# A twelve-block decoder on one core: the turn of the probabilities ahead of the projections in six attentions, and a ternary first layer in three bf16 parts

## The chip, the cores and the metric

One core of a Trainium2 chip runs the whole program in one launch. The metric is the device time of a run in microseconds; less is better. Five engines have a queue each and work in it in order: TensorE (PE in the profile; its weight loads are PEld), VectorE (DVE), ScalarE (ACT), GpSimd (POOL) and SyncE (SP), which starts most of the DMAs. They meet only at semaphores.

## The reference, cut to what matters

The input is 16 sequences of 128 rows of 256 numbers, with a context of the same shape. Twelve residual sublayers follow each other, x = x + f(layernorm(x)). The change touches seven of their parts:

- `l0x`, `l1a`, `l2fa`, `l3x`: attention with 16 heads of 16 columns (`l0x` and `l3x` over the context; `l1a` causal; `l0x` with a key mask; `l3x` with a time bias and four key heads; `l2fa` with no mask).
- `l2a`: causal attention, 16 heads of 64 columns. `l2x`: attention over the context, 8 heads of 64, with a mask of supports.
- `l0f`: a feed-forward layer with ternary weights. W/mean(|W|) is rounded to -1, 0 or 1; h = gelu(x W_fc), normalised over its 1024 columns, then times the ternary W_proj.

```
scores = einsum('bhqd,bhkd->bhqk', q, k) * scale (+ mask or bias)
o      = einsum('bhqk,bhkd->bhqd', softmax(scores), v) @ Wo
```

## The kernel before

**Attention.** A step t is 128 queries of one batch and eight heads. With 16 heads there are T = 32 steps, a batch taking two; with `l2x`'s eight heads there are 16. A group is two batches: four steps, in `l2x` two; there are eight groups. All of it is f32. Step t goes through a pipeline of the engines:

- PE, `score(t)`: the mask goes first into two PSUM banks as a bf16 matmul (not in `l2a`, `l2fa`, `l3x`), then the scores of eight heads in tiles of 64 rows.
- DVE, `row_max(t, 0)` and `row_max(t, 1)`: the row maxima of four heads each, in `l2a` and `l3x` with the bias added.
- ACT, `exps(t, 0)` and `exps(t, 1)`: eight exponentials; some of them also give the row sum.
- DVE in step t+1: row sums and their reciprocal. POOL: the multiplication by it (L994).
- PE, `turn`, in step t+TURN (3 where heads have 16 columns, else 2): eight transposes into the banks probsT[0] and probsT[1]. DVE copies the first out (L937), ACT the second (L1096); both then signal `copied`.
- PE, `values`, in step t+VALUES (TURN+1): the product with v, in column tiles of 32 or 64 (L717, L722). ACT copies it out (L1079).

Between these lie the projections of the next group: c (the context turned, four transposes, L621), y (the rows turned, L616), m (a mask, `l2x`), k, q, v, and o, the output projection of a finished batch (L648). The table `at[(t, sec)]` places them in three places of a step, sec 0, 1 and 2. All share two PSUM banks, `proj`: projection number m uses bank m % 2 and waits (`emptied`) until number m-2 has been copied out by the engine that `by_scalar` names. c and y are ACT's. Small k is DVE's in `l0x`, `l1a` and `l2fa`: eight instructions that spread it over the heads (L809).

Where the projections lie, by step of a group (the order within a place counts):

| | first | second | third | fourth |
|---|---|---|---|---|
| l0x | c at 0; o at 1; y at 2 | k at 1 | o, q at 1 | v at 0 |
| l3x | c at 0; o, y at 2 | k at 1 (by ACT) | q at 1; o at 2 | v at 0 |
| l1a, l2fa | y at 0; o at 1 | k at 0 | q at 0; o at 1 | v at 0 |
| l2x | c, y at 0; o, m at 1; two k at 2 | q at 0; o, q, v at 1; v at 2 | | |
| l2a | one of twelve k, q, v at every place, o at 1 of every second step, y at 2 of the fourth | | | |

The order of PE's queue in a step is score, [values, if `adjacent`], at 0, turn, at 1, [values, if not], at 2. `adjacent` holds for `l2a` and `l0x`. ACT does exps(t, 0), [copy of values], the copies of at 0, exps(t, 1), the copy of probsT[1], the copies of at 1, [copy of values], those of at 2. DVE does both row maxima, the sums of t-1, the copies of at 0, the copy of probsT[0], and those of at 1 and 2; in `l2a` (`between`) the copies of at 0 lie between the two row maxima. The order is written out by hand. The semaphores only say what must be over.

**Ternary feed-forward** (`ternary_ffn_block`). Rounds of 512 rows (four blocks j of 128). `first_layer(g, j)` multiplies the turned rows of block j (f32) with fcT, the turned ternary weights, in two halves of 512 columns with two matmuls each; ACT's gelu and DVE's `hidden_sums` follow. In round t PE does first_layer(t, 0..3) with turn_hidden of round t-1 in it, turns the rows of round t+1 behind j = 2, then does second_layer of t-1. The turned rows of a round are copied out of two banks by DVE (L3119) and ACT (L3201); the first round's come ready from the block before, in `chip.head`.

## Time and profile before

| what | us |
|---|---|
| median of 3 runs | 2851.52 (2845.75 to 2853.3) |
| the profiled execution | 2852.58 |
| its span, first to last instruction | 2850.7 |
| PE busy in it | 2524.3 |
| DVE busy | 1729.2 |
| ACT busy | 1257.8 |
| POOL busy | 856.2 |

Busy is the time in which at least one instruction of the engine runs; PE's ends are modelled, so that a busy PE can still have small gaps. The granted clock of PE was 0.949 of full speed on average. An f32 matmul leaves two records in the trace, a bf16 matmul or a transpose one. In the span l0x's scores run from 255.5 to 407.8 us, l0f's first layers from 435.9 to 537.0, l1a's scores from 582.6 to 737.8, l2a's from 1198.0 to 1487.1, l2x's from 1524.9 to 1690.4, l2fa's from 1721.5 to 1864.8, l3x's from 2268.8 to 2416.1.

### The profile page before, as it was taken

What the parts mean: (1) busy time and instruction counts of PE and PEld (TensorE: products, weight loads), DVE (VectorE), ACT (ScalarE), POOL (GpSimd) and SP (SyncE); (2) the same over time, 40 slices, a digit from 0 to 9 for tenths busy, and PEclk for the clock granted to TensorE, in tenths of its full rate; (3) what the DMA queues carried; (4) which work ended last, traced back from release to release, by engine and by line L of the source; (5) the groups of instructions that cost most, each with busy time, mean ns of one, the idle gap of its engine ahead of it and who ended that gap; (6) DMA issues with size and microseconds to landing.
All of it is one profiled execution on the core that took longest, in us unless ns stands there. A gap on an engine that the chain in (4) does not pass through costs nothing. (4 is left out here: it accounts for less than half of the span.)

```text
span 2850.7 us, 49404 instructions
## 1 busy us (share of the span) xinstructions
PE 2524.3 (89%) x16337; PEld 1828.8 (64%) x16337; DVE 1729.2 (61%) x4957; ACT 1257.8 (44%) x3451; POOL 856.2 (30%) x687
## 2 busy tenths in 40 slices
PE   4998989989799889599998998969969899969997
PEld 2666765766544356477776776748956576449996
DVE  7875986588766644355564567973345588344443
ACT  2333664256455323444443445734432488324342
POOL 4533540045431044122221226631110044132222
PEclk8999999999899899799999999979989999989999
DMA  9001000000300333200001002051130300531110
GB/s 321 15 0 51 14 2 18 1 16 1 84 11 1 58 94 116 96 1 1 1 1 47 18 1 75 2 207 35 39 90 1 87 19 2 192 121 50 53 51 27
DMA packets 155271, 144.08 MB, mean 51 GB/s; under 512 B 62024, under 2 KB 139982, under 8 KB 154640
## 3 DMA queue, kind: packets, MB, share of 16 engines
q1 hardware_dynamic: 142880, 112.17, 13.6%
q0 software_dynamic: 10560, 27.19, 2.8%
q8 instruction: 137, 2.24, 0.3%
q10 hardware_dynamic: 1584, 1.57, 0.2%
q14 instruction: 110, 0.90, 0.1%
HBM read 99.70 MB, written 43.02 MB: 50 GB/s over the span
## 5 line engine op out<-in xcount | busy, mean ns | idle before, releaser
L994 POOL TENSOR_TENSOR room<-room 128x1024 f32<-128x1024 f32 x144 | 273.9, 1902 | 408.7 <-DVE room L927 408.5
L1473 PE MATMUL l3f_out<-room,Y 128*128 x624 | 141.1, 379 | 0.0
L921 DVE TENSOR_REDUCE room<-room 128x8 f32<-128x1024 f32 (+1 forms) x144 | 139.9, 972 | 1.0 <-ACT room L1072 0.8
L3645 DVE SCALAR_TENSOR_TENSOR room<-l1x_v,room 128x512 f32<-128x512 f32 x128 | 86.8, 685 | 65.5 <-ACT room L3791 65.2
L994 POOL TENSOR_TENSOR room<-room,Y 128x1024 f32<-128x1024 f32 x32 | 60.7, 1896 | 215.3 <-DVE Y L927 215.3
L1473 PEld LDWEIGHTS l3f_out<-room,Y 128*128 128x128 f32 x624 | 115.6, 190 | 14.2
L1070 ACT ACTIVATE room<-l2a_scores,Y 128x128 f32<-128x128 f32 x256 | 73.4, 375 | 96.6 <-DVE Y L901 96.6
L3791 ACT ACTIVATE room<-l1x_u 128x512 f32<-128x512 f32 x128 | 76.0, 598 | 76.0 <-PE l1x_v L3460 75.7
L1070 ACT ACTIVATE room<-l0x_scores,room 128x128 f32<-128x128 f32 x256 | 74.0, 390 | 55.0 <-DVE room L904 55.0
L1070 ACT ACTIVATE room<-l1a_scores,room 128x128 f32<-128x128 f32 x256 | 71.6, 387 | 59.4 <-DVE room L904 59.4
L626 PE MATMUL l2a_proj<-room 128*128 128x256 f32 x384 | 90.7, 384 | 0.0
L955 POOL MEMSET room<- 128x3072 f32 (+1 forms) x4 | 9.4, 2338 | 269.9 <-POOLq L144 269.9
L1775 DVE SCALAR_TENSOR_TENSOR Y<-Y,vecs 128x256 f32<-128x256 f32 x39 | 18.9, 485 | 116.6 <-DMA Y<-out,l3f_dest 116.6
L901 DVE CUSTOM_DVE_ANT_0 l2a_scores<-l2a_scores,causal 128x128 f32<-128x128 f32 x256 | 65.7, 323 | 33.0 <-PE l2a_scores L688 32.9
L1473 PE MATMUL l2fm_out<-room,Y 128*128 x368 | 83.1, 379 | 0.0
L1866 ACT COPY l3f_yn<-room 128x2048 f32 x39 | 74.5, 1911 | 16.4 <-DMA sorted_rows<-l3f_yn,l3f_place_i 16.0
L1463 PEld LDWEIGHTS l3f_hidden<-Y,l3f_yn 128*128 128x128 f32 x640 | 75.5, 196 | 5.8 <-DVE Y L1728 5.3
L1463 PE MATMUL l3f_hidden<-Y,l3f_yn 128*128 128x128 f32 x640 | 77.8, 281 | 1.2 <-DVE Y L1728 1.1
L626 PEld LDWEIGHTS l2a_proj<-room 128*128 128x128 f32 x384 | 70.5, 190 | 11.5 <-issue 3.1
L1911 POOL DMA_INDIRECT out<-Y,l3f_dest x39 | 39.1, 1002 | 127.5 <-DVE Y L1775 127.5
L1463 PEld LDWEIGHTS l3f_hiddenT<-Y,l3f_yn 128*128 128x128 f32 x608 | 69.7, 192 | 6.4 <-DVE Y L1728 5.8
L1473 PEld LDWEIGHTS l2fm_out<-room,Y 128*128 128x128 f32 x368 | 68.2, 190 | 8.4
(878 smaller groups left out, 6939.5 us busy)
## 6 DMA issues: line engine op xcount, KB each, us to landing
sorted_rows<-head SPq DMA_DIRECT2D x1, 16640.0 KB, 57.2
room<-in_L_ffn_w SPq DMA_DIRECT2D x16, 1024.0 KB, 13.3
room<-in_L_ffn_W SPq DMA_DIRECT2D x16, 1024.0 KB, 12.5
room<-in_ctx SPq DMA_DIRECT2D x32, 256.0 KB, 3.1
Y<-sorted_rows SPq DMA_DIRECT2D x62, 130.0 KB, 2.1
room<-sorted_rows SPq DMA_DIRECT2D x39, 130.0 KB, 2.1
room<-results SPq DMA_DIRECT2D x8, 512.0 KB, 7.4
room<-in_L_ffn_routed_w SPq DMA_DIRECT2D x4, 512.0 KB
```

Of the source, the lines that this page charges most:

```text
L626: mm = pe.matmul(bank[:, (c - i) * PT:(c - i + 1) * PT], w.v[kind][:, kc, c * P:(c + 1) * P], (y_of(g) if kind == "q" else c_of(g))[:, kc, ...
L901: op = dve.tensor_tensor_reduce(out=bank[:, i, :], in0=bank[:, i, :], in1=addend, scale=-1.0, scalar=FMAX, op0=ALU.add, op1=ALU.min, accum ...
L921: dve.tensor_reduce(rsum[:, u % 2, 0:SUMMED], p[:, u % (TURN + 1), 0:SUMMED, :], AX.X, ALU.add)
L994: pool.tensor_tensor(p[:, u % (TURN + 1), :, :], p[:, u % (TURN + 1), :, :], rinv[:, u % (TURN + 1), :].unsqueeze(2).to_broadcast([P, HEAD ...
L1070: op = act.activation(p[:, t % (TURN + 1), h, :], bank[:, i * P:(i + 1) * P], ACT.Exp, bias=nmx[:, t % 2, h:h + 1], scale=sign)
L1463: mm = pe.matmul(hidden[n % 2][a][:, q * P:(q + 1) * P], stage[:, n % 2, kc * F + f * P:kc * F + (f + 1) * P], rowsT[:, n % 2, kc, :], sta ...
L1473: mm = pe.matmul(obank[n % 2][:, 0:D], hT[:, n % 2, f, :], chip.room[:, bass.ds(at + (SLOT // 2 + f * D), D)], start=(f == 0), stop=(f == ...
L1775: op = dve.scalar_tensor_tensor(out=result[:, n % 2, :], in0=result[:, n % 2, :], scalar=gate[:, n % 2, 0:1], in1=so_far, op0=ALU.mult, op ...
L1866: act.copy(stage[:, n % 2, :], chip.room[:, bass.ds(at, KC * F)]).then_inc(staged, 1)
L1911: pool.indirect_dma_start(final_rows, bass.IndirectOffsetOnAxis(dest[:, n % DESTS:n % DESTS + 1], 0), result[:, n % 2, :], None, bounds_ch ...
L3645: dve.scalar_tensor_tensor(out=W[:, k % 2, p, :], in0=v_bank[n % 2][:, :], scalar=0.0, in1=W[:, k % 2, p, :], op0=ALU.max, op1=ALU.min).th ...
L3791: act.activation(W[:, k % 2, p, :], u_bank[n % 2][:, :], ACT.Relu).then_inc(u_ready, 1)
```

## The change

In all six attentions the turn of the probabilities moves ahead of the projections, and values stand right behind the scores: PE's order becomes score(t), values(t-VALUES), turn(t-TURN), at 0, at 1, at 2. DVE copies probsT[0] right behind the row maxima, ahead of the sums. ACT does the copies of at 0 behind the copy of probsT[1]. `between` ends for `l2a`.

In the ternary feed-forward fcT is bf16 (its values -1, 0 and 1 are exact), and the turned rows are split into three bf16 parts that add up to them: the first is the row rounded, the second the rest rounded, the third what then is left. ACT makes the first and the second, DVE the two subtractions and with the second of them the third. The first layer is three bf16 matmuls in place of each f32 one. For a round beyond the first, ACT and DVE start at j = 2 and end at j = 3 of the round before.

```diff
@@ attention_block
+    turn_first = t_ in ("l1a", "l2fa", "l3x", "l0x", "l2a", "l2x")
     added = plan.mask == "timebias" or t_ in ("l2a",)
-    between = added and not small and not ctxsrc
-    adjacent = t_ in ("l2a", "l0x")
+    between = added and not small and not turn_first
+    adjacent = turn_first or t_ in ("l2a", "l0x")
@@ tensor queue, one step
                     if adjacent and 0 <= t - VALUES < T:
                         values(t - VALUES)
+                    if turn_first and 0 <= t - TURN < T:
+                        turn(t - TURN)
                     for x in at[(t, 0)]:
                         project(x)
-                    if 0 <= t - TURN < T:
+                    if not turn_first and 0 <= t - TURN < T:
                         turn(t - TURN)
@@ vector queue, one step: after both row maxima, ahead of the row sums
+                    if turn_first and 0 <= t - TURN < T:
+                        copy_turned(t - TURN)
...
-                        if sec == 0 and 0 <= t - TURN < T:
-                            u = t - TURN
-                            dve.wait_ge(probsT_ready, 2 * u + 1)
-                            dve.tensor_copy(pT[:, u % 2, 0:UNIT, :], ...).then_inc(copied[0], 1)
+                        if sec == 0 and not turn_first and 0 <= t - TURN < T:
+                            copy_turned(t - TURN)
@@ scalar queue, one step
                     for x in at[(t, 0)]:
-                        if by_scalar(x[1]):
+                        if by_scalar(x[1]) and not turn_first:
                             empty(x)
                     if t < T:
                         exps(t, 1)
...
-                    for x in at[(t, 1)]:
+                    for x in (at[(t, 0)] if turn_first else []) + at[(t, 1)]:
                         if by_scalar(x[1]):
                             empty(x)
@@ ternary_ffn_block
-        fcT = sb("fcT", [P, KC, F])
+        fcT = half_sb("fcT", [P, KC, F])
-        yT = sb("yT", [P, 2, KC, TG])
+        yp = half_sb("yp", [P, 2, PARTS, KC * TG]).rearrange("p a n (c t) -> p a n c t", c=KC)
+        yr = sb("yr", [P, KC, TG])
...
                 def first_layer(g, j):
-                    if j == 0 and g >= first_turned:
-                        for kc in range(KC):
-                            wait_emptied(pe, ("y", g, kc))
+                    if j == 0:
+                        pe.wait_ge(y_split, KC * (g + 1))
...
-                        for kc in range(KC):
-                            mm = pe.matmul(hbank[c][:, :], y_of(g)[:, kc, j * P:(j + 1) * P], fcT[:, kc, c * 512:(c + 1) * 512],
-                                           start=(kc == 0), stop=(kc == KC - 1))
+                        for part in range(PARTS):
+                            for kc in range(KC):
+                                mm = pe.matmul(hbank[c][:, :], yp[:, g % 2, part, kc, j * P:(j + 1) * P], fcT[:, kc, c * 512:(c + 1) * 512],
+                                               start=(part == 0 and kc == 0), stop=(part == PARTS - 1 and kc == KC - 1))
@@ vector queue of it
+                def rest_of_y(g):
+                    for kc in range(KC):
+                        if g < first_turned:
+                            dve.tensor_copy(yp[:, 0, 0, kc, :], chip.head[:, kc, :])
+                            dve.drain()
+                            dve.tensor_tensor(yr[:, kc, :], chip.head[:, kc, :], yp[:, 0, 0, kc, :], ALU.subtract).then_inc(y_rest, 1)
+                        else:
+                            dve.wait_ge(y_first, KC * (g - first_turned) + kc + 1)
+                            dve.tensor_tensor(yr[:, kc, :], bank[kc][:, :], yp[:, g % 2, 0, kc, :], ALU.subtract).then_inc(emptied[kc], 1)
+                def last_of_y(g):
+                    for kc in range(KC):
+                        dve.wait_ge(y_second, KC * g + kc + 1)
+                        dve.tensor_tensor(yp[:, g % 2, 2, kc, :], yr[:, kc, :], yp[:, g % 2, 1, kc, :], ALU.subtract).then_inc(y_split, 1)
...
                 w.wait(dve)
+                rest_of_y(0)
                 threshold(0)
...
+                last_of_y(0)
...
                         if j == 2 and a + 1 < NG:
-                            empty_y(a + 1)
+                            rest_of_y(a + 1)
                             if a + 2 < NG:
                                 normalise(a + 2)
+                        if j == 3 and a + 1 < NG:
+                            last_of_y(a + 1)
@@ scalar queue of it
+                def first_of_y(g):
+                    for kc in range(KC):
+                        wait_filled(act, ("y", g, kc))
+                        act.copy(yp[:, g % 2, 0, kc, :], bank[kc][:, :]).then_inc(y_first, 1)
+                def second_of_y(g):
+                    for kc in range(KC):
...
+                        act.copy(yp[:, g % 2, 1, kc, :], yr[:, kc, :]).then_inc(y_second, 1)
...
+                second_of_y(0)
                 for q in (0, 2, 1, 3):
                     if place[("fc", 0, q)][0] % 2 == 1:
                         copy_fc(act, q)
...
                     for j in range(GR):
+                        if j == 3 and a + 1 < NG:
+                            second_of_y(a + 1)
                         if a < NG:
                             gelu(a, j)
...
                         if j == 2 and a + 1 < NG:
-                            empty_y(a + 1)
+                            first_of_y(a + 1)
```

## Rows read from the trace of the kernel before

**Rows 1.** Busy time in windows: two batches' steps in l1a, l2fa, l3x, l0x, l2x, l2a; l0f.
```profile
core 0: us, PE busy (x) PEld busy (x) DVE busy (x) ACT busy (x) POOL busy (x), PEclk, DMA share, GB/s
654.98:675.61 20.63, 20.48 (x172) 14.35 (x173) 18.75 (x37) 12.72 (x43) 10.86 (x7) 1.00 0.00 1
1772.60:1791.08 18.48, 18.33 (x164) 13.90 (x165) 16.62 (x37) 14.21 (x60) 12.90 (x9) 1.00 0.01 3
2321.50:2340.50 19.00, 18.19 (x168) 13.61 (x168) 15.84 (x87) 17.01 (x69) 9.63 (x6) 1.00 0.06 15
358.10:378.50 20.40, 20.39 (x178) 15.01 (x177) 19.05 (x39) 13.00 (x45) 10.86 (x7) 1.00 0.01 2
1593.60:1617.20 23.60, 22.75 (x152) 17.15 (x152) 13.71 (x33) 10.04 (x29) 5.83 (x4) 1.00 0.06 17
1389.80:1430.60 40.80, 40.80 (x277) 32.06 (x276) 22.48 (x90) 18.26 (x53) 10.86 (x7) 1.00 0.00 1
436.00:560.00 124.00, 119.99 (x505) 81.96 (x505) 74.37 (x153) 44.30 (x65) 0.00 (x0) 0.99 0.00 1
```

**Rows 2.** Timeline of l0x, PE and ACT, a group's first step: start, duration, engine, line.
```profile
355.39 0.64 PE L717 MATMUL l0x_out<-room 128*32 128x128 f32 x16
355.96 0.66 PE L621 MATMUL l0x_proj<-ident,room 128*128 128x128 f32 x4
356.21 1.14 ACT L1070 ACTIVATE room<-l0x_scores,room 128x128 f32<-128x128 f32 x4 [1.56 <-DVE room L904]
356.45 1.04 PE L699 MATMUL l0x_probsT<-ident,room 128*128 128x128 f32 x8
...
357.33 1.03 PE L648 MATMUL l0x_proj<-room 128*128 128x256 f32 x4
357.38 0.62 ACT L1020 COPY room<-l0x_proj 128x512 f32<-128x512 f32 x1
357.85 1.19 ACT L1070 ACTIVATE room<-l0x_scores,room 128x128 f32<-128x128 f32 x4
...
358.19 0.60 PE L616 MATMUL l0x_proj<-ident,room 128*128 128x128 f32 x4
```

**Rows 3.** Timeline of l3x: a wait of PE, and ACT in a group's first step.
```profile
2343.86 1.10 PE L634 MATMUL l3x_proj<-room 128*128 128x64 f32 x8 [0.56 <-ACT room L1041]
...
2348.65 1.14 ACT L1070 ACTIVATE room<-l3x_scores,room 128x128 f32<-128x128 f32 x4 [0.97 <-DVE room L901]
...
2350.13 0.41 ACT L1072 ACTIVATE room<-l3x_scores,room 128x128 f32<-128x128 f32 x1
...
2351.52 0.64 ACT L1096 COPY room<-l3x_probsT 128x512 f32<-128x512 f32 x1
```

**Rows 4.** Timeline of l2x, a group's first step; its scores end at 1590.83.
```profile
1591.96 1.14 ACT L1070 ACTIVATE room<-l2x_scores,room 128x128 f32<-128x128 f32 x4 [3.87 <-DVE room L907]
...
1593.63 1.99 PE L648 MATMUL l2x_proj<-room 128*128 128x256 f32 x8 [0.84 <-ACT room L1020]
```

**Rows 5.** Timeline of l2fa, DVE and ACT: key expansion and the row maximum behind it.
```profile
1805.18 3.65 DVE L809 TENSOR_SCALAR room<-l2fa_proj,vecs,block_of 128x256 f32<-128x256 f32 x8
...
1809.35 1.27 DVE L904 TENSOR_REDUCE room<-l2fa_scores 128x4 f32<-128x512 f32 x2
...
1810.06 1.14 ACT L1070 ACTIVATE room<-l2fa_scores,room 128x128 f32<-128x128 f32 x4 [3.02 <-DVE room L904]
```

**Rows 6.** Groups by line and shape on PE, l0f's first layer and l0x's masks.
```profile
L3025 PE MATMUL l0f_hidden<-room 128*128 128x512 f32 x96 | 43.0, 592 | 0.0
L675 PE MATMUL l0x_scores<-l0x_mask_b,ident_b 128*128 128x512 bf16 x64 | 19.1, 380 | 6.8 <-ACT room L1070 4.6 <-DVE room L809 2.2
```

**Rows 7.** Timeline of l0f's first round: VectorE's copy of rows, PE's longest wait.
```profile
449.86 0.69 DVE L3119 COPY room<-l0f_bank 128x512 f32<-128x512 f32 x1 [2.14 <-PE l0f_bank L2995]
...
459.74 1.97 PE L3033 MATMUL l0f_bank<-ident,room 128*128 128x128 f32 x16 [2.61 <-DVE room L3135]
```

**Rows 8.** Windows around a wait in l3x and around l0f's; granted clock third from the end.
```profile
2284.00:2289.00 5.00, 4.85 (x26) 4.06 (x26) 3.54 (x23) 4.46 (x22) 2.28 (x2) 0.61 0.00 0
457.00:463.00 6.00, 3.39 (x21) 2.54 (x21) 5.19 (x8) 3.36 (x5) 0.00 (x0) 1.00 0.01 3
```

23 lines of the change are left out of this document (11 added, 12 removed).

## The prediction, made before the changed kernel ran

> **What bounds the kernel now.** I read the busy times of each stage first, then the timeline of one repeating stretch of every attention, then the groups by line and shape for single durations. Over whole groups of two batches TensorE (PE) is busy 20.48 of 20.63 us in l1a, 18.33 of 18.48 in l2fa, 18.19 of 19.00 in l3x, 20.39 of 20.40 in l0x, 22.75 of 23.60 in l2x and 40.80 of 40.80 in l2a; in the ternary feed-forward (l0f) 120 of 124 [rows 1]. VectorE is close behind in l0x (19.05) and l1a (18.75), ScalarE in l3x (17.01). So PE's queue sets the pace, and the reader has to ask two things: which waits inside it go, and which new ones come when its work is put in another order. The chain of waits that ended last lies in the last stage, which is not touched.
>
> A step t of the small attentions is: scores, values of t-4, turn of t-3 and up to three projections at the places sec 0, 1, 2. Projections share two PSUM banks: number m may start only when number m-2 is copied out.
>
> **Price of one step.** I put zero at the end of the scores. From the starts in l0x: values 0.57 (355.39 to 355.96), four transposes of c 0.45 to 0.49, turn 0.88 (0.93 right behind values), the output projection o 0.86 [rows 2]. ScalarE starts its first four exponentials at +0.82 and is on its next instruction 1.02 later; a copy of a 512-column bank takes 0.62, and its follower starts 0.47 after it [rows 2].
>
> **Part 1, less switching (gain).** Scores use 64-row tiles, values 32-column tiles (l2a, l2x: 64). In l1a and l2x, which have a mask matmul ahead of the scores, the new order has three changes of tile mode a step where there were four. Comparing l1a's step with l0x's, which already has scores and values adjacent, one change is worth about 0.14 us. l2fa and l3x have no mask matmul and keep three; there, as in l2a and l0x, only 0.05 a step is left. Some waits go too: in l2fa and l1a 0.3 us a group, where the turn waited for the copy that VectorE made behind the key expansion; in l3x 0.56 for the value projection's bank [rows 3] and as much spread over two other places; in l2x 0.84 ahead of o [rows 4].
>
> **Part 2, the context copy comes late (loss).** In l0x, l3x and l2x ScalarE now copies the sec-0 bank (the turned context, c) only behind the second exponentials and the copy of probsT. In the first step of a group l0x projects c, o, y in this order, so y has c's bank. PE would be at y at 0.57+0.93+0.44+0.86 = +2.8. ScalarE: second exponentials from +1.99 (the copy of c stood there, 357.38), probsT copy from +3.0, c from +3.47, done +4.08, seen by PE 0.06 later: +4.14. Stall 1.33 us. Before, the copy ended at 358.00 and y began at 358.19 [rows 2]: no wait. Five groups have c, o and y: +6.7, less 0.3 from part 1: **l0x +6.4**.
>
> l3x has the same order of banks, later exponentials (start 2348.65, +1.23 after the scores) and dearer ones: four with sums take 1.39 (2350.13 to 2351.52) [rows 3]. c is free at 1.23+1.02+0.16+1.38+0.46+0.60+0.06 = +4.91 against a PE at +2.81: stall 2.1. PE's own work is 17.6 a group (19.0 less 1.2 of waits and 0.2 of switching), with ScalarE's 17.01 busy us beside it [rows 1]; in two other steps values, now right behind the scores, wait 0.1 and 0.6 for the last probsT copy. 17.6+2.1+0.1+0.6 = 20.4: +1.4 in five groups, **l3x +7** (one group without o gains 0.3).
>
> In l2x c, y, o stand in this order and o has c's bank. Exponentials start at +1.13 (1591.96) [rows 4]; then copy of values 0.51, exponentials 1.0, the padding's exponential 0.19, probsT 0.46, c 0.60: +4.98, against a PE at +2.83. Stall 2.15 in place of 1.0. The first key projection then waits 0.45 for o's bank, as values no longer lie between them. With 0.2 to 0.3 back from part 1 the group grows by 1.1; five such groups, 1.5 and 1.2 in the two groups of the start: **l2x +8**.
>
> **Part 3, values wait behind the key expansion.** In l1a and l2fa k stands at sec 0 of the second step. It now starts at +1.5 instead of 0, so VectorE's eight instructions (3.65 us) run from +3.43 to +7.06. The row maximum of the next step starts behind them; exponentials follow 0.71 later (1809.35 to 1810.06) [rows 5]. l2fa's next scores need them: 7.06+0.71+1.14+0.06 = +8.97 against a PE at +8.58 (a step of 4.39, then 0.57+0.93, q 1.73, o 0.96), stall 0.39. The values behind these need the probsT copy: 7.77+1.02+0.15+1.38+0.65+0.06 = +11.03 against +10.04, stall 0.99. The group costs 18.0 (18.48 less 0.3 of waits and 0.2 of switching) +1.4 = 19.4: +0.9, six groups: **l2fa +5.5**. In l1a the steps are longer (mask matmul, 0.53) and the exponentials cheaper (no sums): stall 0.2, the group comes to 20.63-0.3-0.57+0.2 = 19.95: **l1a -4.4** over six to seven groups. VectorE's issue time of 19.4 just fits. l2a: VectorE's row maxima are no longer split by a projection; the sec-0 bank is free at +5.1, PE wants it at +5.4: no stall, 0.05 x 31 = **l2a -1.4**. Behind the last scores of l1a, l2fa, l3x and l2x one copy of values leaves the chain, 0.3 each: **-1**. DMAs, GpSimd's order and the weights are unchanged; GpSimd has one or two steps of slack.
>
> **Part 4, l0f.** A 512-column f32 matmul is two records, spaced 0.43 us: twelve runs of eight take 43.0, so 3.58 each, and (3.58-0.59)/7 = 0.43. A bf16 one of the same size is a single record: 32 pairs take 19.1, so 0.60 a pair, less 0.38 for one leaves 0.21 to 0.22 [rows 6]. First layer per 128 rows: 8 x 0.43 = 3.44 becomes 12 x 0.213 = 2.56, gain 0.87; sixteen times is 13.8. But not all of it counts. Added on VectorE per 512 rows: four subtractions of about 0.65 in place of one copy of 0.69 [rows 7]; on ScalarE four copies of 0.59 in place of one. In the first round nothing lies between first layers: the pieces of rows 512 to 1023 are ready at about 453.4, so PE waits some 3 us, and again for the normalised rows, which VectorE finishes at about 458.6; the turn that began at 459.74 behind a 2.61 us wait [rows 7] begins only 1.1 earlier. From there eleven first layers count: 9.6. Together 10.7, less 1.7 for a fall of the clock after two such waits: **l0f -9**. Bounds: -13.8 (all counts) and +3 (the new VectorE work, 4 x 0.65 x 3 groups, all on the path and the first layer no gain beyond it). At the start the split of the head lies beside ScalarE's 1.9 us of magnitudes; uncovered it would cost 2.5.
>
> The Trainium skill, TensorE: Matmul & The Clock Gate, Back-to-back issue gap, gives about 131 ns as the sustained spacing of 512-column matmuls; by that twelve would take 1.57 us and l0f would gain 11 more. The row here has 0.21, and I go by the row.
>
> **Sum.** 6.4+7+8+5.5-4.4-1.4-1-9 = +11.1. Waits of 2 us can halve PE's clock: behind such a one in l3x the granted clock was 0.61 over 5 us, so the lower of its levels (1.2 GHz against 2.4) for most of them [rows 8]: 5 x 0.39 = 1.95, some of it in waits, so about 1.7 lost. I add one or two of these, 2 us. On the profiled execution's 2852.6 (span 2850.7 and 1.9 around it) this gives 2865.7; its median of runs is 1.1 lower, so **2865 us**.
>
> **Rivals.**
> (a) Faster: the banks come free in time and PE runs through. It decides at one point: c copied out by +2.8 in l0x and l3x, o's bank in l2x likewise. For it: ScalarE is busy only 13.0 of 20.4 us in l0x and 10.0 of 23.6 in l2x [rows 1], and PE is the bound. Against it: the instructions stand in one queue, and their starts leave no gap before +3.5. Then part 1 is pure gain: l1a 5, l2fa 3, l3x 8, l2x 8, l2a 1.4, l0f 12: about 2814.
> (b) Same: the new waits cost half of what I sum (13 instead of 27 us), against gains of 16: 2849. For it: part 3's lateness rests on steps of 0.1 us.
> (c) Slower still: each of the ten stalls of 2.1 us in l3x and l2x drops the clock. 10 x 1.7 less what I counted: 2880. For it the first of [rows 8]; against it the second, where the clock stayed at 1.00 around l0f's wait of 2.61. The Trainium skill names the pattern on the same page, HAM oscillation — how this bites in real kernels: short bursts between waits keep the clock low again and again. By it (c) would hold; the trace is divided.
>
> **Chances.** Forecast 0.50, (a) 0.15, (b) 0.23, (c) 0.12. What this kernel's runs can tell from no change is 0.3%, 8.6 us. Faster: (a) and a little of (b), 0.20; same: the rest of (b) and the low side of the forecast, 0.24; slower 0.56. The likeliest case alone is 2857 to 2873. The range takes in (b), (c) and the edge of (a), where only the c stalls are missing: 2838 to 2882.
>
> **What would show it.** In l0x, the transposes of y (L616) idle 1.3 us before them on ScalarE's copy of c; in l3x 2.1; in l2x 2.1 before o. In l2fa, values wait about 1 us on ScalarE's probsT copy once a group. Groups: l0x 21.7, l1a 19.95, l2a 40.6, l2fa 19.4, l3x 20.4, l2x 24.7 us. In l0f first layers of 2.56 us, later rounds 3.5 us shorter, and two waits in the first round. I am wrong if y starts without a wait: then (a).

## The result, and the profile after

The changed kernel takes **2890.55 us** (median of 4 runs, 2883.74 to 2892.86), the kernel before, beside it on the same chip, 2848.64 (4 runs, 2845.37 to 2853.3). The ratio is 1.0137, its 95% interval 1.0119 to 1.0155: the medians lie 41.9 us apart. The forecast was 2865 within 2838 to 2882: the direction was right, the size was not, and the time lies outside the range. The profiled execution has a span of 2889.3 us, 38.6 above before.

The first view is the busy time by stretch, one whole group of two batches for each attention, and for l0f the stretch that answers to the one of before. The columns are those of [rows 1]. In order: l1a, l2fa, l3x, l0x, l2x (two groups, one behind the other), l2a, l0f.

```profile
core 0: us, PE busy (x) PEld busy (x) DVE busy (x) ACT busy (x) POOL busy (x), PEclk, DMA share, GB/s
667.48:687.39 19.91, 19.86 (x175) 14.49 (x173) 18.83 (x37) 12.48 (x44) 10.85 (x7) 1.00 0.01 2
1806.88:1826.42 19.54, 18.21 (x166) 13.81 (x165) 17.00 (x37) 14.14 (x61) 12.93 (x9) 1.00 0.00 1
2387.85:2408.46 20.61, 17.97 (x168) 13.79 (x169) 16.04 (x86) 17.10 (x67) 9.66 (x7) 1.00 0.00 1
343.62:365.40 21.78, 20.57 (x177) 14.85 (x177) 19.14 (x38) 13.06 (x44) 10.87 (x8) 1.00 0.02 4
1607.16:1633.38 26.22, 24.13 (x155) 18.28 (x153) 13.19 (x33) 9.82 (x29) 5.83 (x4) 0.93 0.05 16
1633.38:1658.24 24.86, 22.56 (x154) 17.22 (x153) 13.18 (x33) 9.82 (x29) 5.83 (x4) 1.00 0.06 17
1353.57:1394.16 40.59, 40.59 (x277) 32.06 (x276) 22.18 (x90) 17.95 (x53) 10.85 (x7) 1.00 0.00 1
446.00:562.00 116.00, 108.02 (x570) 77.03 (x568) 79.24 (x163) 48.76 (x75) 0.00 (x0) 0.98 0.00 1
```

Beside [rows 1] the reader sees three things. In l1a and l2a, PE is busy nearly all the time before and after, and the group became shorter (20.63 to 19.91, 40.80 to 40.59) by fewer busy us (20.48 to 19.86 in l1a), not by fewer waits. In l0x PE had no idle time (20.39 of 20.40) and now has 1.2 us a group; in l2fa 1.3 instead of 0.15; in l3x 2.6 instead of 0.8: the group grew by new idle time, not by work. And in l2x the length goes by turns, 26.2 and 24.9, with a granted clock of 0.93 in the longer one.

The second view is the list of all waits of PE: what it waited for, us in total, times, longest.

```profile
engine line waited for: us in total, times, longest us
PE l2x_proj L649 <- ACT room L1027: 10.0, 5, 2.0
PE l3x_proj L617 <- ACT room L1027: 7.3, 5, 1.5
PE l0x_proj L617 <- ACT room L1027: 6.0, 5, 1.2
PE l2fa_out L718 <- issue: 8.1, 9, 0.9
PE l3x_out L718 <- issue: 6.0, 9, 0.9
```

L1027 is ScalarE's copy of the turned context, the bank that part 2 of the prediction is about: three attentions, five waits in each. Before, that copy (L1020 there) is in the same list for l2x alone (4.2 us in 5 waits, 0.8 the longest, ahead of o; [rows 4] is one of them). L718 is the small values' matmul behind the scores, where part 3 expects the wait for the probabilities' copy.

The third view is the timeline of l0x at the start of a group, as [rows 2] of before. The columns are start, duration, engine, line, what it does, and in brackets the idle time ahead of it.

```profile
342.44 0.65 ACT L1103 COPY room<-l0x_probsT 128x512 f32<-128x512 f32 x1
342.90 0.67 ACT L1027 COPY room<-l0x_proj 128x512 f32<-128x512 f32 x1
343.62 0.65 PE L617 MATMUL l0x_proj<-ident,room 128*128 128x128 f32 x4 [1.21 <-ACT room L1027]
```

In [rows 2] ScalarE's copy of c stands between the two sets of exponentials and y's transposes start with no wait. Here c's copy stands behind probsT's copy, ends at 343.57, and y starts 0.05 later.

Where the 38.6 us come from, by stage (from the stage's first matmul to that of the next) and within an attention by part: the stretch from the first to the last scores, and the tail from the last scores to the stage's last matmul. The last two rows are stages that the change doesn't touch.

| stage | after less before | stretch of the scores | tail | forecast |
|---|---|---|---|---|
| l0x | +10.1 | +9.0 | +1.5 | +6.4 |
| l3x | +9.0 | +9.0 | +0.2 | +7 |
| l2x | +14.6 | +14.1 | +0.5 | +8 |
| l2fa | +9.5 | +7.5 | +2.4 | +5.5 |
| l1a | -1.7 | -3.2 | +0.8 | -4.4 |
| l2a | +3.7 | +0.3 | +3.2 | -1.4 |
| l0f | -8.1 | | | -9 |
| l1x (not touched) | +3.3 | | | 0 |
| all others (not touched) | -1.9 | | | 0 |

The code of l1x is the same in all kernels of this case, yet its length in their fourteen traces runs from 219.0 to 227.7 us, and the granted clock goes with it (0.96 over 220.4 us in e1, 0.91 over 227.5 in this one). The runs can't show that its 3.3 us are an effect of the change.

### The profile page after: what moved, and what is told of

The parts are those of the page before. It is cut to its first block and busy times, and to the rows that moved or that the text cites. A ratio compares the mean times of both kernels' runs of the same rounds, so it can differ in the third digit from the quotient of the medians.

```text
span 2889.3 us, 49559 instructions
## 1 busy us (share of the span) xinstructions
PE 2516.9 (87%) x16401; PEld 1832.6 (63%) x16401; DVE 1743.8 (60%) x4972; ACT 1258.4 (44%) x3462; POOL 856.9 (30%) x687
## 5 line engine op out<-in xcount | busy, mean ns | idle before, releaser
L1001 POOL TENSOR_TENSOR room<-room 128x1024 f32<-128x1024 f32 x144 | 273.9, 1902 | 457.7 <-DVE room L936 457.7
L1001 POOL TENSOR_TENSOR room<-room,Y 128x1024 f32<-128x1024 f32 x32 | 60.7, 1896 | 217.3 <-DVE Y L936 217.3
L1480 PEld LDWEIGHTS l3f_out<-room,Y 128*128 128x128 f32 x624 | 115.6, 190 | 14.1
L1782 DVE SCALAR_TENSOR_TENSOR Y<-Y,vecs 128x256 f32<-128x256 f32 x39 | 18.9, 484 | 112.8 <-DMA Y<-out,l3f_dest 112.7
L908 DVE CUSTOM_DVE_ANT_0 l3x_scores<-l3x_scores,room 128x128 f32<-128x128 f32 x256 | 65.0, 325 | 22.4 <-PE l3x_scores L682 22.1
```

Source lines behind the costliest of these rows:

```text
L908: op = dve.tensor_tensor_reduce(out=bank[:, i, :], in0=bank[:, i, :], in1=addend, scale=-1.0, scalar=FMAX, op0=ALU.add, op1=ALU.min, accum ...
L1001: pool.tensor_tensor(p[:, u % (TURN + 1), :, :], p[:, u % (TURN + 1), :, :], rinv[:, u % (TURN + 1), :].unsqueeze(2).to_broadcast([P, HEAD ...
L1480: mm = pe.matmul(obank[n % 2][:, 0:D], hT[:, n % 2, f, :], chip.room[:, bass.ds(at + (SLOT // 2 + f * D), D)], start=(f == 0), stop=(f == ...
L1782: op = dve.scalar_tensor_tensor(out=result[:, n % 2, :], in0=result[:, n % 2, :], scalar=gate[:, n % 2, 0:1], in1=so_far, op0=ALU.mult, op ...
```

## The experiments

Each kernel is the changed one with the edit shown. Times stand beside runs of the kernel before on the same chip (medians 2849.7 to 2851.0). Where there was only one timed run, the stages of its trace are what is read; steady groups of one and the same code agree between traces within 0.05 us but for one here and there, tails and first groups do so only where the clock does.

**e1, the ternary block alone**

```diff
-    turn_first = t_ in ("l1a", "l2fa", "l3x", "l0x", "l2a", "l2x")
+    turn_first = t_ in ()
```

> The changed ternary feed-forward alone; all six attentions as before. My theory (each stage's time is its own and the loss lies in the attentions): l0f's TensorE stretch stays at 134.6 us as in the changed kernel, against 142.7 before, so 2841 to 2845 us against 2849 to 2852, 0.3% faster. Rival (moving a stage in time also changes its neighbours, as l1x's 3.3 us longer stretch without any edit could mean): l1x is 223.8 us here too and the gain is 4 to 5 us. If l1x is back at 220.6, its 3.3 us were chance or came from the attentions ahead of it.

2848.89 us (10 runs), ratio 0.9985, interval 0.9970 to 0.9999. l0f takes 138.5 us against 144.9 before, and the steady groups of the attentions have before's lengths. So l0f is a gain: 6.4 us in this stage (8.1 in the changed kernel; 136.5 to 138.5 us over the traces with this code). In the whole it is 0.15% by the ratio, 4.3 us, and 2.1 us between the medians, hardly above what can be measured, and the median missed the 2841 to 2845 that were expected. Why the whole shows less than the stage isn't settled; l1x alone, untouched, varies by as much, and is at 220.4 us here, so that nothing ties its 3.3 us to l0f.

**e2, the attentions alone** (the function ternary_ffn_block as before)

> The changed attentions alone; the ternary feed-forward as before. My theory: about 46 to 48 us slower than the kernel before (39 of the whole change plus 8 that l0f gave back), 2896 to 2899 us; by stage l0x +10, l1a -2, l2a +4, l2x +14, l2fa +10, l3x +9. Rival (the two parts disturb each other): the sum of this run's and the other run's changes differs from the whole change by more than 5 us.

2892.25 us (4 runs), ratio 1.0143, 1.0113 to 1.0174: below the expected 2896 to 2899. The two medians' differences, -2.1 and +41.3, make the whole change's within 3 us, so the parts don't disturb each other by more. The whole loss sits in the attentions' new order, and the stages show the same lengths as in the changed kernel within 0.8 us, but for l0x (7.3 above before instead of 10.1, the difference lying ahead of its second group, where the clock is 1.00 here and 0.83 in the changed kernel) and l1a (+0.3 instead of -1.7, the tail).

**e3, the context copy between the exponentials again**

```diff
-                        if by_scalar(x[1]) and not turn_first:
+                        if by_scalar(x[1]) and (not turn_first or x[1][0] == "c"):
...
-                    for x in (at[(t, 0)] if turn_first else []) + at[(t, 1)]:
+                    for x in ([x for x in at[(t, 0)] if x[1][0] != "c"] if turn_first else []) + at[(t, 1)]:
```

> The changed kernel, with one part of ScalarE's order undone: the copy of the turned context (c) stands again between the first and the second four exponentials; all else as changed. If the late copy makes the new wait (my step for l0x, l3x and l2x): in l0x y no longer waits and a group takes 20.4 us (was 21.77); in l3x the wait ahead of y (1.7) goes, group 18.9 to 19.6 (was 20.61); in l2x o waits 0.4 to 0.5 in place of 2.17, no fall of the clock in steady groups, group 22.9 to 23.2 (was 24.87 and 26.21 by turns). l0x 7, l3x 6 to 8, l2x 10 to 14 us less, 2862 to 2866 in all. Rival (values right behind the scores, or TensorE's new order, make the loss whatever ScalarE does): groups stay within 0.3 us of the changed kernel's. l1a, l2a, l2fa have no c and stay as they are under both.

2868.11 us (1 run), span 2866.3: 23 of the 38.6 us are gone by the place of this one copy, 2 us fewer than expected. Groups: l0x 21.77 to 20.38, l3x 20.61 to 19.1, l2x 24.86 and 26.21 to 23.48 (before: 20.40, 18.97, 23.58). l2x's group in this kernel:

```profile
1605.00:1628.50 23.50, 22.56 (x154) 17.20 (x153) 13.96 (x33) 9.84 (x28) 5.83 (x4) 1.00 0.06 18
```

From l2x's third group on, every group is at full clock again. The late copy is the cause of the stalls of 1.2 to 2.0 us in the steady groups of all three, and of the falls of the clock in l2x with them. In l3x the values' waits stay (0.53, 0.21 and 0.54 us in a group).

Not all of l2x came back: its stage still takes 204.7 us against 201.2, and nearly all of that lies in its second group. Only c was moved; y's copy (L1023) still stands behind the second exponentials, and in that group the key projections wait for it:

```profile
1554.02 6.66 PE L627 MATMUL l2x_proj<-room 128*128 128x256 f32 x16 [2.23 <-ACT room L1023]
```

Before, the same place had a wait of 0.53 us. The sixteen records take 3.7 us at full clock, 6.66 here, and the group has 24.0 us instead of 20.5. y's early copy was not tried.

**e4, VectorE's copy of the turned probabilities behind the reciprocal**

```diff
-                    if turn_first and 0 <= t - TURN < T:
-                        copy_turned(t - TURN)
                     if 0 <= t - 1 < T:
...
+                    if turn_first and 0 <= t - TURN < T:
+                        copy_turned(t - TURN)
```

> The changed kernel with one part of VectorE's order undone: its copy of the turned probabilities stands behind the row sums and the reciprocal of step t-1, not ahead of them. Theory, made from the tails of the changed kernel: with few projections left the turn waits for GpSimd, the copy for the turn, the sums of the next step for the copy, and GpSimd for these; l2a's tail (last scores to last matmul) goes from 25.2 back to 22 us, l2fa's from 17.4 to 15, l0x's from 17.3 to 15.8, l1a's from 17.2 to 16.4, about 8 us less in all, while steady groups (l1a 19.91, l2fa 19.54, l0x 21.77) stay within 0.1 to 0.2 us. Rival (the tails are longer because values now stand ahead of the turn in TensorE's queue): tails stay as they are. Second rival: the late copy makes the steady groups of l1a and l2fa longer by 0.3 us or more, as values wait for it.

2892.58 us (1 run). l2a's tail goes from 25.22 to 22.06, before's 22.05. l2x's goes from 20.44 to 19.07, below before's 19.92. Those of l2fa, l0x and l1a move by 0.1 to 0.3 only, where 0.8 to 2.4 were expected. So l2a's tail is explained, these are not, and the whole time shows nothing of the 4 us: in one run, other stages have grown by as much. PE's waits in l2a's tail, first in the changed kernel, then here:

```profile
1501.79 1.09 PE L723 MATMUL l2a_out<-room 128*64 128x128 f32 x16 [0.72 <-DVE room L898]
1504.79 1.97 PE L700 MATMUL l2a_probsT<-ident,room 128*128 128x128 f32 x8 [1.91 <-POOL room L1001]
```

```profile
1502.97 1.09 PE L723 MATMUL l2a_out<-room 128*64 128x128 f32 x16 [1.18 <-DVE room L898]
1504.39 1.09 PE L700 MATMUL l2a_probsT<-ident,room 128*128 128x128 f32 x8 [0.32 <-POOL room L1001]
```

It was a ring: the turn waits for the probabilities that GpSimd scales (L1001), GpSimd for VectorE's reciprocal, and the reciprocal stood behind a copy (L898) that waits for the turn before. While scores follow, the steps are long enough to hide it. At the end it costs 1.6 us of waiting, and the next turn takes 1.97 us instead of 1.09, at the lower clock.

**e8, the turn ahead of the values at the end**

```diff
+                    ending = t >= T - 1 and t_ in ("l2fa", "l1a", "l2x", "l3x")
+                    if ending and 0 <= t - TURN < T:
+                        turn(t - TURN)
                     if adjacent and 0 <= t - VALUES < T:
                         values(t - VALUES)
-                    if turn_first and 0 <= t - TURN < T:
+                    if turn_first and not ending and 0 <= t - TURN < T:
                         turn(t - TURN)
```

> The changed kernel, but from the last step with scores on the turn stands ahead of the values in l2fa, l1a, l2x and l3x, as it did before the change. Theory (the tail is longer because the turn now waits in PE's queue behind values that wait for the probsT copy behind the last exponentials): l2fa's tail from the last scores to the stage's last matmul 17.4 -> 15.0 to 15.5, l1a 17.2 -> about 15.5. Rival (the tail's length is the clock's, which falls after the last step's wait, or the late copies on ScalarE): all tails unchanged within 0.5. Steady groups unchanged.

2888.55 us (1 run). l2fa's tail 17.38 to 15.73, l1a's 17.20 to 16.49, l2x's 20.44 to 20.88. l3x's is 17.61 instead of 19.28, but that tail was 17.9 to 18.1 in three other traces with its code unchanged, so it tells nothing. l2fa at the end, in the changed kernel and here:

```profile
1899.36 0.65 PE L718 MATMUL l2fa_out<-room 128*32 128x128 f32 x16 [2.77 <-ACT room L1103]
```

```profile
1899.76 0.63 PE L700 MATMUL l2fa_probsT<-ident,room 128*128 128x128 f32 x4 [0.65 <-DVE room L901]
1901.69 0.66 PE L700 MATMUL l2fa_probsT<-ident,room 128*128 128x128 f32 x4 [1.30 <-ACT room L1106]
```

The values' wait for ScalarE's copy, which stands behind eight exponentials, held the turn behind them in PE's queue. With the turn ahead of them it is done in that time. The theory holds for l2fa (1.65 of 2.4 us) and in part for l1a (0.7 where 1.7 was expected), and has no hold on l2x. With the wait of 2.77 gone, the granted clock over l2fa's tail is 1.00 again, as before the change; in the changed kernel it is 0.90.

**e9, the values at the end of the step again**

```diff
-    adjacent = turn_first or t_ in ("l2a", "l0x")
+    adjacent = t_ in ("l2a", "l0x")
```

> The changed kernel with the values back at the end of the step in l1a, l2fa, l2x and l3x (l0x and l2a had them behind the scores already); the turn still stands ahead of all projections and ScalarE still copies the sec-0 bank late. It parts the two moves of the change. Theory (two separate prices: the late context copy, which stays, and the values' wait for probsT, which goes; and a gain from fewer changes of tile mode, which goes): l2fa group 19.55 -> 18.6 to 18.9 (only the scores' 0.48 is left), l3x 20.61 -> 19.9 to 20.3, l2x about 25, l1a 19.91 -> 20.4 to 20.7; l2fa's tail back at 15. Rival (the turn's place is what costs, through the key expansion): l2fa stays above 19.3.

2895.76 us (1 run). l2fa's group 19.55 to 18.63 and its tail to 14.95, as expected: 0.9 us of its 1.07 a group came from the values' place. l1a's tail stayed at 17.23. Its group went from 19.91 to 20.15: what the values beside the scores save there is 0.24 a group of four steps, 0.06 a step, all told (the price of a change of tile mode by itself is not measured by it); the rest of l1a's gain (20.62 to 20.15) comes from the turn's place. l3x missed its 19.9 to 20.3 and stayed at 20.57: most of the values' waits are gone, but PE is busy for 18.52 us a group in place of 17.97, and y's wait for c grew from 1.53 to 1.66. And l2x missed its expectation (about 25): 27.49 in every steady group. In it o waits 2.55 us for c's bank, where it waited 2.00, and runs at the lower clock each time:

```profile
1637.89 3.02 PE L649 MATMUL l2x_proj<-room 128*128 128x256 f32 x8 [2.55 <-ACT room L1027]
```

o itself takes 1.89 us at full clock (e11 has it without a wait) and 3.02 here.

**e10, key projection ahead of the turn (l2fa), last turn behind its projection (l0x)**

```diff
+                    ahead = [x for x in at[(t, 0)] if t_ == "l2fa" and x[1][0] == "k"]
+                    for x in ahead:
+                        project(x)
+                    ending = t_ == "l0x" and t >= T - 1
-                    if turn_first and 0 <= t - TURN < T:
+                    if turn_first and not ending and 0 <= t - TURN < T:
                         turn(t - TURN)
...
```

> The changed kernel with two edits in two stages. In l2fa the key projection alone stands ahead of the turn again (values stay behind the scores); in l0x, from the last step with scores on, the turn stands behind the sec-0 projection again. l2fa, theory (two prices there: the turn ahead of k makes the key expansion 0.9 us later, which is the scores' wait of 0.48 and a part of the values' 1.11): group 19.55 -> 18.9 to 19.1. Rival (only the values' place costs): 19.5. l0x, theory (the tail is 1.5 to 4 us longer than before because the clock falls there, 0.79 to 0.83 against 0.99, and it falls because the order of the last projections was changed): tail 17.3 -> 15.8, clock 0.99. Rival (the fall comes from something else in the stage): tail stays above 17.

2901.94 us (1 run). Both theories fell. l2fa's group became longer, 20.95. The waits of VectorE over that group:

```profile
engine line waited for: us in total, times, longest us
DVE room L903 <- PE l2fa_probsT L700: 2.4, 2, 2.1
```

L903 is the copy of the turned probabilities, and it stands ahead of the key expansion (L817). With k ahead of the turn the copy waits 2.1 us for the turn, and the expansion waits behind it, its input long there. In l0x the tail stayed at 17.27: the place of the turn among its last projections isn't what holds it.

**e11, that and the values last, c between the exponentials** (with the edits of e3, and of e10 in l2fa)

```diff
-    adjacent = turn_first or t_ in ("l2a", "l0x")
+    adjacent = t_ in ("l2a", "l0x")
```

> Only the turn's place is left of the change in l1a, l2fa, l2x and l3x: values stand last in the step as before, ScalarE copies the context bank between the exponentials, and in l2fa the key projection stands ahead of the turn. Theory: nothing is left that costs; l2fa 18.3 to 18.5 (before 18.48), l3x 18.9 to 19.1, l2x 23.5 to 23.9, l1a 20.15 as with the values last alone; l2fa's tail 15.0. That puts the values' new place at 0.2 us a group to the good in l1a (19.91 against 20.15) and at 0.5 or more to the bad in l2fa. Rival (the turn's place costs by itself, too): l2fa above 18.6, l3x and l2x 0.5 above before.

2875.93 us (1 run). l2fa 20.48, presumably for the same reason, as VectorE's order is that of e10. l2x 24.97, so the values last are worse there than behind the scores (23.48 in e3): not foreseen and not followed up. l3x came out better than before: 18.67 against 18.97, its tail 16.15 against 19.13, the stage 182.0 against 186.4. The tail's part goes with the clock, 1.00 here against 0.82: with before's code it was 17.54 to 19.14 in three traces, at 0.90 and 0.82.

```profile
2326.00:2344.67 18.67, 18.26 (x168) 13.75 (x169) 15.40 (x83) 17.40 (x70) 10.09 (x7) 1.00 0.06 16
```

PE is busy 18.26 of 18.67 us: with c back between the exponentials and the values last, the turn's early place is a gain of 0.3 us a group in l3x.

**e13, key projection ahead of the turn and VectorE's copy behind the expansion (l2fa)** (PE's order there as in e10)

```diff
-                    if turn_first and 0 <= t - TURN < T:
+                    if turn_first and not (t_ == "l2fa") and 0 <= t - TURN < T:
                         copy_turned(t - TURN)
...
-                        if sec == 0 and not turn_first and 0 <= t - TURN < T:
+                        if sec == 0 and (not turn_first or t_ == "l2fa") and 0 <= t - TURN < T:
                             copy_turned(t - TURN)
```

> The changed kernel, but in l2fa both the key projection stands ahead of the turn (PE) and VectorE's copy of the turned probabilities behind the key expansion, as before the change; the values stay behind the scores. Theory (key projection, key expansion, turn and copy are one chain over two queues: with the key projection alone moved, VectorE's copy stood ahead of the expansion and waited 2.1 us for the turn, group 20.95; moved together, only the values' place is left as a price): 18.8 to 19.1. Rival (the key projection's place itself is bad with values behind the scores, whatever VectorE does): above 19.6.

2909.66 us (1 run). The theory fell again, and by more: groups of 21.28 and 22.96 by turns. The waits over two groups:

```profile
engine line waited for: us in total, times, longest us
PE l2fa_out L718 <- DVE room L902: 5.8, 4, 2.5
DVE Y L863 <- PE l2fa_proj L649: 6.1, 4, 3.4
```

Now the values, directly behind the scores, wait up to 2.5 us for VectorE's copy (L902), which stands behind the expansion, and from the third group on the clock falls by turns behind that wait (0.93 over the longer group). So in l2fa the three moves hang together: values behind the scores need VectorE's copy ahead of the expansion, and a copy there needs the turn ahead of the key projection. The change has all three and pays 1.07 a group; with k's place undone it is 20.95, with k's and the copy's 21.3 to 23.0, with k's and the values' 20.48. Of what was tried, only the values' place can be undone alone (18.63), or all three, which is the kernel before (18.48).

**e7, all six attentions, mended** (the edits of e3 and e4, and in l0f the third pieces made directly behind the rests)

```diff
                             rest_of_y(a + 1)
+                            last_of_y(a + 1)
                             if a + 2 < NG:
                                 normalise(a + 2)
-                        if j == 3 and a + 1 < NG:
-                            last_of_y(a + 1)
```

> The changed kernel in all six attentions with three mends together: ScalarE copies the context bank between the exponentials, VectorE copies the turned probabilities behind the reciprocal, and in l0f the third pieces are made directly behind the rests. Theory (the late context copy 21 us, the l2a ring 3.5, l0f 2; what is left is l2fa's key expansion, 9, and the tails): 2891 - 27 = 2860 to 2866, so still slower than before. Rival (each stall's end frees clock falls too): 2850 to 2856.

2862.45 us (4 runs), ratio 1.0046, 1.0030 to 1.0061: at the expected place, and still slower than before. But its parts are not those of the expectation. l0x has 21.43 a group where e3 alone had 20.38, as the two edits don't add up there: k now waits 0.75 us for VectorE, whose key work stands behind the late copy.

```profile
330.04 1.99 PE L627 MATMUL l0x_proj<-room 128*128 128x256 f32 x8 [0.75 <-DVE room L812]
```

And l0f gained nothing (138.9 us, against 136.5 to 138.5 without the edit). The wait moved by one place. First l0f in the changed kernel, then in e6, which has the same l0f as e7; the line in the middle of each, L3041, is the turn of the normalised rows:

```profile
463.43 4.44 PE L3033 MATMUL l0f_hidden<-room 128*128 128x512 bf16 x12 [2.95 <-DVE room L3138]
468.66 1.97 PE L3041 MATMUL l0f_bank<-ident,room 128*128 128x128 f32 x16 [0.80 <-DVE room L3154]
489.53 5.66 PE L3055 MATMUL l0f_out<-room 128*128 128x256 f32 x25 [1.61 <-DVE X L3164]
```

```profile
452.80 2.76 PE L3033 MATMUL l0f_hidden<-room 128*128 128x512 bf16 x12 [0.41 <-DVE room L3138]
460.76 3.53 PE L3041 MATMUL l0f_bank<-ident,room 128*128 128x128 f32 x16 [5.20 <-DVE room L3154]
483.37 6.96 PE L3055 MATMUL l0f_out<-room 128*128 128x256 f32 x31 [1.79 <-DVE X L3164]
```

Early pieces take PE's first wait from 2.95 to 0.41 and its second from 0.80 to 5.20: in the first round PE waits for VectorE's pieces or for its normalised rows, in either of the two orders tried. That VectorE's chain of both is the bound there fits, but no run shortened it.

**e6, the new order in l1a and l2a alone** (with the edits of e4, and of e7 in l0f)

```diff
-    turn_first = t_ in ("l1a", "l2fa", "l3x", "l0x", "l2a", "l2x")
+    turn_first = t_ in ("l1a", "l2a", )
```

> The new order in l1a and l2a alone (the other four attentions as before), VectorE's copy behind the reciprocal, the three bf16 pieces in l0f with the third made early. Theory (l1a -2 to -4, l2a -1 to -5, l0f -8 to -10): about 14 below before in the profile, 2836 to 2843. Rival (the stages' gains are lost to the clock in what follows, as the single measured part l0f alone gave only 2.1 of its 6.4 us in the median): 2845 to 2850.

2844.13 us (10 runs), ratio 0.9977, 0.9968 to 0.9987: faster than before, and just above the theory's 2843. l1a has 19.91 a group and l2a 40.60, l2a's tail 22.05; the steady groups of l0x, l2x, l2fa and l3x have before's lengths.

**e12, what the runs say is good of the change** (with the edit of e4 in l2a alone and that of e3; l0f as in the changed kernel)

```diff
+    turn_first = t_ in ("l1a", "l2a", "l3x", )
...
+    adjacent = t_ in ("l1a", "l2a", "l0x")
```

> What the runs say is good of the change, and no more: the new order in l1a and l2a (there with VectorE's copy behind the reciprocal); in l3x the turn first, values last, and the context copy between the exponentials; l0x, l2x and l2fa as before; three bf16 pieces in l0f. Theory (gains over before by stage: l1a 1.8, l2a 0.4, l3x 2 to 4 from a group of 18.67 against 18.97 and a shorter tail, l0f 6 to 8): 2850 - 10 to 14 = 2836 to 2841, below the 0.9977 of the version without l3x. Rival (l3x's short tail was the clock's chance): 2843 to 2846.

2841.43 us (12 runs), ratio 0.9963, 0.9950 to 0.9977: 9.5 us below before's median of 2850.94 (17 runs), 49 below the changed kernel. The theory's figure was 2836 to 2841, its rival's 2843 to 2846. The stages give l3x 182.2 (before 186.4), l1a 183.0 (before 183.2: groups 19.91, but a tail of 18.9 us against 16.4, at a clock of 0.82 against 0.90), l2a 336.5 (336.6), l0f 136.5 (144.9). l3x's short tail came again, 16.15 at a clock of 1.00, so that it is hardly chance; why the clock holds there isn't shown. So what is left of the change is worth 0.2 to 0.5%, most of it in l0f and l3x.

## Why the prediction was wrong, step by step

**Part 2, the context copy comes late: right in its mechanism, and in its size by errors that cancel.** Forecast groups against those measured: l0x 21.7 and 21.77, l3x 20.4 and 20.61, l2x 24.7 and 24.86 where the clock holds. The waits stand where they were put: y in l0x 1.33 forecast, 1.21 measured; y in l3x 2.1 and 1.53, the values there 0.6 and 0.1 against 0.67 and 0.39; o in l2x 2.15 and 2.00, then k 0.45 and 0.29 (0.09 in the long groups). In l3x the waits come to 2.6 where 2.8 were forecast, and PE's own work to 17.97 where I had 17.6: I took 1.2 us of waits off a group whose idle time in [rows 1] is 0.81. In l2x the terms as they stand (2.15 for 1.0, 0.45 more, 0.25 back) give 1.35 a group and not the 1.1 that I wrote; 1.28 was measured. e3 takes the waits for c away in l0x and l3x and leaves 0.3 in l2x's steady groups. The decisive point of rival (a), c copied out by +2.8, was not met, and (a) is out.

**Part 3, values behind the key expansion: the place right, the term 0.15 a group too small.** l2fa 19.4 forecast, 19.55 measured: the scores wait 0.32, the values 0.95 (0.39 and 0.99 forecast), and PE is busy 18.21 where I had 18.0, having taken off 0.3 of waits from a group with 0.15 of idle time [rows 1]. The profile puts the second on "issue", which means that it shows nothing to wait for; but ScalarE's copy of the probabilities ended 0.1 us ahead of the values' start, and e9, which takes the values from there, has the wait no more. l1a 19.95 and 19.91. l2a 40.6 and 40.6.

**Part 1, less switching: l1a's total right by luck, its terms wrong.** Of l1a's 0.67 a group, 0.57 was to be the switching of tiles, at 0.14 a step. e9, where the values' place alone is switched, has 0.06 a step. The larger part of l1a's 0.71 is the turn's early place, 0.47 a group; what makes it so isn't shown, as nearly all of it is busy time.

**Part 4, l0f: right but for 0.9 us.** -8.1 measured, -9 forecast. A first layer takes 2.59 us (2.56 forecast), twelve matmuls of 512 columns at 0.216 each. The Trainium skill, TensorE: Matmul & The Clock Gate, Back-to-back issue gap, has about 131 ns for the sustained spacing of such matmuls, by which, as an estimate, the stage would have gained 11 us more, and about 216 ns for a single one; the trace has the second, in runs of twelve. The two waits of the first round came, at 2.95 and 0.80, and the first layer behind the 2.95 took 4.44 us where others took 2.75, the 1.7 us that were set aside for the clock.

**The step that failed is the sum, in three terms.**

First, the ends. Part 3 closes with one copy of values leaving the chain behind the last scores, 0.3 each, together -1. Measured, the six tails grew by 8.6 us, so this term alone misses by 9.6. In l2a it is the ring of e4 (3.2). In l2fa it is the values' place (e9 brings back all of the 2.4), 1.65 of it by the turn held behind the values (e8), and in l1a e8 brings back 0.7 of 0.8, though e9 brings back nothing there. I had followed the new order only while scores keep coming, where steps are long and the short rings over three engines stay hidden; at the end the steps are short, and exactly there the new order puts VectorE's copy ahead of the reciprocal and the turn behind the values. The other 1.5, in l0x, goes with the clock. The windows start at the values that wait in the tail and end with the next stage's first matmul, 4.7 us behind the tail (second column the length; the clock is 0.99, then 0.83):

```profile
412.10:428.70 16.60, 9.36 (x109) 6.97 (x109) 8.70 (x23) 6.52 (x13) 2.82 (x2) 0.99 0.08 24
```

```profile
421.00:438.90 17.90, 10.91 (x108) 7.85 (x109) 11.06 (x26) 6.58 (x13) 3.40 (x2) 0.83 0.07 21
```

The first is before, the second after. PE's waits are nearly the same in both (2.4 and 2.0 us before, 2.5 and 1.8 after). Each of the ten traces with l0x in the new order has such a tail, 17.1 to 19.8 us, the four with l0x as before have 15.8 to 15.9. e3 and e10 show that neither the late c nor the order of the last projections does it. What does stays open. The clock has a share in the other tails too: from the last scores to the stage's last matmul it was 1.00 before and 0.90 after in l2fa, 1.00 and 0.93 in l2a, 0.90 in both in l1a, and 0.82 and 0.91 in l3x, where by this luck the tail grew by only 0.2.

Second, the clock: the Sum adds one or two falls, 2 us. In l2x alone there is more. Behind the wait of 2 us ahead of o the clock is halved in every second group, which costs 1.35 each, twice; and the start of the stage has a wait of 4.95 us where it was 3.59, with sixteen records at the lower clock behind it:

```profile
1539.39 6.68 PE L627 MATMUL l2x_proj<-room 128*128 128x256 f32 x16 [4.95 <-ACT room L1027]
1561.77 0.23 PE L640 MATMUL l2x_proj<-ident_big,l2x_valid 128*128 128x128 bf16 x1 [2.54 <-ACT room L1027]
1562.69 5.31 PE L627 MATMUL l2x_proj<-room 128*128 128x256 f32 x16 [0.52 <-ACT room L1023]
```

Before, the first of these took 5.38 us behind its 3.59; at full clock it is 3.69. The wait of 2.54 was 0.84, and two runs of eight records such as stand in the third took 1.99 each. The granted clock over o and what follows it in a long group, 0.59, so the lower level (1.2 GHz against 2.4) for most of it:

```profile
1609.70:1613.00 3.30, 3.23 (x10) 2.46 (x11) 0.00 (x0) 0.94 (x3) 3.16 (x3) 0.59 0.07 19
```

Rival (c) has this mechanism, and its 2880 is nearer to the result than my forecast; but its rule, that each of the ten stalls of 2.1 us drops the clock, is not what the trace shows. In the steady groups the clock fell in l2x by turns and never in l3x and l0x, which are at 1.00. The Trainium skill, TensorE: Matmul & The Clock Gate, HAM oscillation — how this bites in real kernels, describes bursts of matmuls that are shorter than the waits between them. Here some 20 us of work lie between waits of 2 us, so that the prediction's "by it (c) would hold" took that section too far.

Third, the starts, and the rest of the stretches. I multiplied steady groups by five or six, with 2.7 us for the first two groups of l2x. Those two grew by 5.1 us (20.8 and 20.5 to 23.7 and 22.7), the second group of l2fa by 1.9, the first of l0x by 2.3. The last of these is not the change's. The windows are the first group of l0x in the kernel before, in the changed one, in e2, which has the changed attentions, and in e6, which has l0x as before (third number from the end the clock):

```profile
255.00:272.70 17.70, 13.71 (x76) 8.91 (x77) 14.16 (x27) 11.09 (x37) 8.37 (x6) 1.00 0.13 34
254.80:274.80 20.00, 16.48 (x76) 10.19 (x77) 14.47 (x27) 11.09 (x37) 8.31 (x6) 0.83 0.13 31
257.30:275.00 17.70, 13.67 (x76) 8.87 (x77) 14.23 (x27) 11.03 (x37) 8.38 (x6) 1.00 0.20 41
255.00:274.90 19.90, 16.37 (x76) 10.19 (x77) 14.66 (x27) 11.09 (x37) 8.32 (x6) 0.83 0.16 37
```

Either order has this group at 17.7 us with the clock at 1.00 and at some 20 with 0.83: it goes by the execution, and the changed kernel's trace had the worse draw. Over the stretch of the scores, losses and gains come to +36.7 us where my terms had 21.1: 6.1 us more in l2x (its start 2.4, two falls of the clock 2.7, the rest its groups), 2.6 in l0x, 2.0 in l3x, 2.0 in l2fa, 1.7 in l2a and 1.2 in l1a.

Together: stretches 15.6 above the forecast, less the 2 that I had set aside for the clock, tails 9.6, l0f 0.9, untouched stages and the attentions' heads 1.3. That is 25.4; the profiled execution took 2891.1 against a forecast of 2865.7 for it, 25.4 as well. Of these 25.4, some 4 (l1x and l0x's first group, 3.3 and 2.3, less 1.9 in other untouched stages) are differences that the traces show between executions and not between kernels; without them the time would lie at about 2887 and still outside the range.

## What to carry to other kernels

When an order of instructions is changed, follow it in three regions, not one: the steady step, the first group and, above all, the last steps, where nothing long is left to cover a ring through three engines. An engine that is not the bottleneck can still set the pace by the place of one copy in its queue: here one line of ScalarE's order was 23 of 39 us, with that engine busy 44% of the span. And an order that comes as a package (turn, copy, values) should be tried part by part and stage by stage: turn, copy and values together are a gain in the groups of l1a and a loss in those of l2fa, and in l3x the early turn is a gain only with the context copy between the exponentials and the values last.

## What the runs showed of the hardware

Behind which wait PE's clock falls has no sharp bound in these traces, but is ordered. The same wait in every steady group, five or six times each: 1.2 us (l0x), never; 1.5 to 1.7 (l3x), never; 2.0 (l2x, changed kernel), every second time; 2.46 (l2fa, e13), four times in six; 2.55 (l2x, e9), each time. The price of one is 1.0 to 1.5 us, as the eight records behind it take 2.8 to 3.4 us in place of 1.9. It is no law: single waits of 2.4 to 2.6 us left the clock at 1.00 in l0f's first round [rows 7, 8] and in l0x's tail before the change, and one of 2.5 in that tail after it did not.

One and the same code can differ in length between two executions by the clock alone: l1x, untouched in all kernels, took 219.0 to 227.7 us, the first group of l0x 17.7 to 20.7. A single profile can't show an effect of less than that in a whole kernel; by stage and by steady group it can.
